# Constants of a transformer layer made on chip, one weight load issued later, the first projection and two GpSimd jobs moved

### What is the reference?

```python
imp = (gelu(x @ W1 + b1) @ W2 + b2)[..., 0]          # importance of each token
idx = sort(top_k(imp, 64))                           # 64 tokens kept per batch
k, v = split(x[idx] @ Wkv)                           # 4 key/value heads of 16
q = rope(x @ Wq); k = rope(k, idx)                   # 16 query heads of 16
scores = q @ k.T * 16 ** -0.5, masked where idx > position
out = (softmax(scores) * sigmoid(imp[idx])) @ v @ Wo
x = layernorm(x + out)
g, u = (x @ gate_w.T) * gate_s, (x @ up_w.T) * up_s  # 704 wide, ternary weights
x = layernorm(x + ((silu(g) * u) @ down_w.T) * down_s)
```

### Which lines change?

The array `const` is no longer loaded. GpSimd makes identity, bf16 identity, index row and head pattern with memset, iota and affine_select behind the landing of `early`; DVE writes ones, half masks and the ones columns of `vblk` before xT has landed. SP waits for `early` before it issues wqkv's load and all behind it. TensorE projects tile 0 before the transpose of batch 0's importances and before batch 1's first layer, after 9 warm-up products in place of 11. The gated half masks `gatem` are gone: `values` multiplies by the gate and by the half mask in one instruction. On GpSimd `values` of batch 1 and `norm1` of tiles 1 and 2 stand ahead of dw's low pieces.

```diff
 SyncE
             sp.dma_start(xT[:, :, seq(0)], xT_d[:, :, seq(0)]).then_inc(l_xT[0], 16)
+            sp.wait_ge(l_early, 16)
             sp.dma_start(wqkv[:, :, :], wqkv_d).then_inc(l_qkv, 16)
             sp.dma_start(xT[:, :, seq(1)], xT_d[:, :, seq(1)]).then_inc(l_xT[1], 16)
-            sp.dma_start(const[:, :], const_d).then_inc(l_const, 16)
 GpSimd, at the start
             pool.wait_ge(l_early, 16)
             pool.tensor_scalar(minus_b2[:, :], b2, -1.0, 1.0, ALU.mult, ALU.mult).then_inc(s_mb2, 1)
+            nc.gpsimd.memset(ident, 1.0).then_inc(s_ident, 1)
+            nc.gpsimd.memset(identb[:, :], 1.0).then_inc(s_identb, 1)
+            nc.gpsimd.memset(blk, SCALE).then_inc(s_blk, 1)
+            nc.gpsimd.affine_select(out=ident, in_=ident, pattern=[[-1, P]], compare_op=ALU.is_equal, ...)
+            nc.gpsimd.affine_select(out=identb[:, :], in_=identb[:, :], pattern=[[-1, P]], ...)
+            nc.gpsimd.iota(iota.rearrange("p (s k) -> p s k", s=COPIES), pattern=[[0, COPIES], [1, KS]], ...)
+            nc.gpsimd.affine_select(out=blk, in_=blk, pattern=[[-HD, HH]], compare_op=ALU.is_ge, ...)
+            nc.gpsimd.affine_select(out=blk, in_=blk, pattern=[[HD, HH]], compare_op=ALU.is_ge, ...)
             pool.wait_ge(s_xhi1, 1)
...
 GpSimd, after norm1(0)
-                if g <= DW_PIECES:
-                    low(dw_lo, dw, dw_hi, g - 1, DW_PIECES, s_dw_hi, s_dw_lo)
-                norm1(g)
-                if g == 1:
-                    values(pool, nc.gpsimd, 1)
+                if g == 1:
+                    values(pool, nc.gpsimd, 1)
+                norm1(g)
+                if g <= DW_PIECES:
+                    low(dw_lo, dw, dw_hi, g - 1, DW_PIECES, s_dw_hi, s_dw_lo)
 values(engine, ops, b)
-            engine.wait_ge(s_gatem, b + 1)
+            engine.wait_ge(s_half_of, 5)
+            engine.wait_ge(s_gate, b + 1)
             engine.wait_ge(s_sel, b + 1)
-                ops.tensor_scalar(vblk[:, b, :, j, 0:HD], v4, gatem[:, b, j:j + 1], None, ALU.mult).then_inc(s_vblk, 1)
+                ops.tensor_scalar(vblk[:, b, :, j, 0:HD], v4, gate_sel[:, b:b + 1], halfm[:, j:j + 1], ALU.mult, ALU.mult).then_inc(s_vblk, 1)
 ScalarE
             act.activation(xT_hi[:, :, seq(1)], xT[:, :, seq(1)], ACT.Copy).then_inc(s_xhi1, 1)
+            take_qkv(0)
             gelu(1)
-            for g in range(NT):
+            for g in range(1, NT):
                 take_qkv(g)
 VectorE, gates(b)
                 v.reciprocal(gate_sel[:, b:b + 1], eg1[:, b:b + 1]).then_inc(s_gate, 1)
-                dve.wait_ge(s_gate, b + 1)
-                v.tensor_scalar(gatem[:, b, :], halfm, gate_sel[:, b:b + 1], None, ALU.mult).then_inc(s_gatem, 1)
 VectorE, at the start
+            v.memset(ones, 1.0).then_inc(s_half_of, 1)
+            for copy in range(2):
+                here = slice(copy * KS, (copy + 1) * KS)
+                for half in range(2):
+                    v.memset(halfm[here, half:half + 1], float(half == copy)).then_inc(s_half_of, 1)
+                    v.memset(vblk[here, :, :, half, HD], float(half == copy)).then_inc(s_ones, 1)
             dve.wait_ge(l_xT[0], 16)
...
-            dve.wait_ge(l_const, 16)
-            for half in range(COPIES):
-                rows = slice(half * KS, (half + 1) * KS)
-                v.tensor_copy(identb[rows, :], ident[rows, rows]).then_inc(s_identb, 1)
-            for b in range(NB):
-                v.tensor_copy(vblk[:, b, :, :, HD], halfm.unsqueeze(1).to_broadcast([P, KVH, 2])).then_inc(s_ones, 1)
+            dve.wait_ge(s_iota, 1)
             v.tensor_copy(iota_psum, iota).then_inc(s_iotap, 1)
 TensorE
-            WARM_UP = 11
+            WARM_UP = 9
             for c in range(DC):
                 h_mm(0, c)
             imp_mm(0)
+            pe.wait_ge(s_wqkv_lo, 1)
+            pe.wait_ge(s_xlo, 1)
+            qkv_mm(0)
+            own_mm(0)
             h_mm(1, 0)
             h_mm(1, 1)
-            own_mm(0)
-            pe.wait_ge(s_wqkv_lo, 1)
-            pe.wait_ge(s_xlo, 1)
-            for g in range(NT - 1):
+            for g in range(1, NT - 1):
                 qkv_mm(g)
             select(0, 0)
```

More of the change, by code:

```diff
@@ L75, in layer_kernel @@
 def layer_kernel(nc, early_d, xT_d, x_d, wqkv_d, wo_d, gu_d, dw_d, ds_d,
-                 const_d, table_d, out_d):
+                 table_d, out_d):
     with ExitStack() as ctx:
@@ L125, in layer_kernel @@
         blk = const[:, BLK_AT:BLK_AT + HH]
-        identb = sb("identb", [P, KS], BF16)
+        identb = sb("identb", [P, P], BF16)
         hT = sb("hT", [P, NB, L // 2])
@@ L137, in layer_kernel @@
         sel = sb("sel", [P, NB, SELW])
-        gatem = sb("gatem", [P, NB, 2])
         ks = sb("ks", [P, NB, KVH, HD])
@@ L184, in layer_kernel @@
         l_xT = [sem(f"l_xT{b}") for b in range(NB)]
[L185 to L189, removed]
+        l_early, l_qkv, l_table, l_x, l_wo, l_gu, l_dw, l_ds = (
+            sem(n) for n in ("l_early", "l_qkv", "l_table", "l_x", "l_wo", "l_gu", "l_dw", "l_ds"))
+        names = """warm ident iota blk half_of xhi xlo xhi1 xlo1 wqkv_hi wqkv_lo gu_hi gu_lo dw_hi dw_lo lo_sum flagp flag order row identb ones eps half mb2 h hT impb imp ownp impc iotap rank S2 eg eg1 gate
+            qkv qraw qc qs qr qTp qT selp sel kc ks krep kT kblk vblk maskT
             scores nmax sh pr prTp prT pv rden o oTp oT wo y1 st1 mv1 ve1 rs1 nm1 x1 x1Tp x1T x1lo
@@ L192, in layer_kernel @@
         s = {n: sem("s_" + n) for n in names}
-        (s_warm, s_xhi, s_xlo, s_xhi1, s_xlo1, s_wqkv_hi, s_wqkv_lo, s_gu_hi, s_gu_lo, s_dw_hi, s_dw_lo, s_lo_sum, s_flagp, s_flag, s_order, s_row, s_identb, s_ones, s_eps, s_half, s_mb2, s_h, s_hT, s_impb, s_imp, s_ownp, s_impc, s_iotap, s_rank, s_S2, s_eg, s_eg1,
+        (s_warm, s_ident, s_iota, s_blk, s_half_of, s_xhi, s_xlo, s_xhi1, s_xlo1, s_wqkv_hi, s_wqkv_lo, s_gu_hi, s_gu_lo, s_dw_hi, s_dw_lo, s_lo_sum, s_flagp, s_flag, s_order, s_row, s_identb, s_ones, s_eps, s_half, s_mb2, s_h, s_hT, s_impb, s_imp, s_ownp, s_impc, s_iotap, s_rank, s_S2, s_eg, s_eg1,
          s_gate, s_qkv, s_qraw, s_qc, s_qs, s_qr, s_qTp, s_qT, s_selp, s_sel, s_kc, s_ks, s_krep, s_kT,
-         s_kblk, s_gatem, s_vblk, s_maskT, s_scores, s_nmax, s_sh, s_pr, s_prTp, s_prT, s_pv, s_rden, s_o,
+         s_kblk, s_vblk, s_maskT, s_scores, s_nmax, s_sh, s_pr, s_prTp, s_prT, s_pv, s_rden, s_o,
          s_oTp, s_oT, s_wo, s_y1, s_st1, s_mv1, s_ve1, s_rs1, s_nm1, s_x1, s_x1Tp, s_x1T, s_x1lo, s_gup, s_sil,
@@ L409, in pick @@
             def pick(c):
+                pool.wait_ge(s_iota, 1)
                 pool.wait_ge(s_rank, NT + c + 1)
@@ L422, in _ @@
             pool.tensor_scalar(minus_b2[:, :], b2, -1.0, 1.0, ALU.mult, ALU.mult).then_inc(s_mb2, 1)
+            nc.gpsimd.memset(ident, 1.0).then_inc(s_ident, 1)
+            nc.gpsimd.memset(identb[:, :], 1.0).then_inc(s_identb, 1)
+            nc.gpsimd.memset(blk, SCALE).then_inc(s_blk, 1)
+            pool.wait_ge(s_ident, 1)
+            nc.gpsimd.affine_select(out=ident, in_=ident, pattern=[[-1, P]], compare_op=ALU.is_equal, fill=0.0,
+                                    base=0, channel_multiplier=1).then_inc(s_ident, 1)
+            pool.wait_ge(s_identb, 1)
+            nc.gpsimd.affine_select(out=identb[:, :], in_=identb[:, :], pattern=[[-1, P]], compare_op=ALU.is_equal, fill=0.0,
+                                    base=0, channel_multiplier=1).then_inc(s_identb, 1)
+            nc.gpsimd.iota(iota.rearrange("p (s k) -> p s k", s=COPIES), pattern=[[0, COPIES], [1, KS]], base=0,
+                           channel_multiplier=0, allow_small_or_imprecise_dtypes=True).then_inc(s_iota, 1)
+            pool.wait_ge(s_blk, 1)
+            nc.gpsimd.affine_select(out=blk, in_=blk, pattern=[[-HD, HH]], compare_op=ALU.is_ge, fill=0.0,
+                                    base=0, channel_multiplier=1).then_inc(s_blk, 1)
+            pool.wait_ge(s_blk, 2)
+            nc.gpsimd.affine_select(out=blk, in_=blk, pattern=[[HD, HH]], compare_op=ALU.is_ge, fill=0.0,
+                                    base=HD - 1, channel_multiplier=-1).then_inc(s_blk, 1)
             pool.wait_ge(s_xhi1, 1)
@@ L670, in gates @@
                 v.reciprocal(gate_sel[:, b:b + 1], eg1[:, b:b + 1]).then_inc(s_gate, 1)
-                dve.wait_ge(s_gate, b + 1)
-                v.tensor_scalar(gatem[:, b, :], halfm, gate_sel[:, b:b + 1], None, ALU.mult).then_inc(s_gatem, 1)
             def key_blocks(b):
                 dve.wait_ge(s_kT, b + 1)
+                dve.wait_ge(s_blk, 3)
                 for c in range(DC):
@@ L890, in own_mm @@
             def own_mm(b):
-                pe.wait_ge(l_const, 16)
+                pe.wait_ge(s_ident, 2)
                 for c in range(NT):
@@ L965, in scores @@
                     mm(score_places(k)[:, q, :], maskT[rows, b, t * P:(t + 1) * P],
-                       identb[rows, :].unsqueeze(1).to_broadcast([KS, QH, KS]), start=True, stop=False)
```

(11 more changed lines are left out.)

### Where does the old version spend its time?

The page is one execution under the profiler, slowest core; times in us unless marked ns, Lnnn a source line. Parts: engine busy times, 40 slices in busy tenths (PEclk is TensorE's granted clock), DMA queues, the critical chain, the costliest instruction groups (busy, mean ns, idle before and its releaser), DMA issues.

```text
span 108.9 us, 2103 instructions
## 1 busy us (share of the span) xinstructions
PE 98.8 (91%) x657; PEld 78.9 (73%) x657; DVE 76.3 (70%) x185; ACT 67.2 (62%) x145; POOL 70.8 (65%) x111
## 2 busy tenths in 40 slices
PE   5949999999999999797999999999989999999910
PEld 2325998676887778584787889978868787899900
DVE  1059947768999999998477886175744684588882
ACT  5015557489949758494495556837475537786870
POOL 7200899999799999998935050506985444599830
PEclk9999999999999999999999999999999999999997
DMA  2999996000000000000000000000000000000334
GB/s 73 247 315 385 403 371 259 0 6 0 0 3 0 12 0 0 0 0 0 0 6 0 0 0 6 0 0 0 0 0 6 3 0 0 0 9 0 119 122 145
DMA packets 3899, 6.78 MB, mean 62 GB/s; under 512 B 1328, under 2 KB 2736, under 8 KB 3632
## 3 DMA queue, kind: packets, MB, share of 16 engines
q1 hardware_dynamic: 3744, 6.43, 17.2%
q10 hardware_dynamic: 144, 0.20, 0.7%
HBM read 5.59 MB, written 1.05 MB: 61 GB/s over the span
## 4 chain that ended last, share of the span: by engine, by line
PE 64%; DVE 9%; POOL 6%; issue 6%; ACT 6%; DMA 5%; POOLq 0%; DVEq 0%; ACTq 0%
PE bank L995 10%; PE bank L902 7%; PE bank L979 6%; PE twins L1041 6%; PE twins L1052 5%; DMA xT_mem<-xT_dram 5%; PE bank L1052 5%; PE bank L913 4%; PE twins L968 4%; PE bank L1041 4%; PE bank L1021 3%; PE twins L965 2%; PE bank L942 2%; PE twins L876 2%; DVE nmax L759 1%
## 5 line engine op out<-in xcount | busy, mean ns | idle before, releaser
L995 PE MATMUL bank<-vblk,prT 128*128 128x34 f32 x128 | 15.9, 269 | 1.3 <-ACT prT L566 0.8
L995 PEld LDWEIGHTS bank<-vblk,prT 128*128 128x128 f32 x128 | 15.6, 192 | 1.9 <-ACT prT L566 1.0
L290 DVE SCALAR_TENSOR_TENSOR sh<-twins,early,pr 128x512 f32<-128x512 f32 (+1 forms) x12 | 9.0, 750 | 11.2 <-ACT pr L500 11.0
L500 ACT ACTIVATE pr<-twins,early 128x512 f32<-128x512 f32 (+1 forms) x12 | 8.2, 685 | 9.5 <-PE twins L1052 9.5
L759 DVE TENSOR_REDUCE nmax<-twins 128x8 f32<-128x512 f32 x16 | 10.9, 683 | 3.7 <-PE twins L968 3.7
L406 POOL TENSOR_TENSOR hid_lo<-sh,hid_hi 128x512 fp32r<-128x512 f32 x7 | 9.0, 1291 | 6.1 <-ACT hid_hi L506 6.0
L1041 PE MATMUL twins<-xT_hi,gu_hi 128*128 128x512 f32 x44 | 12.7, 406 | 0.0
L566 ACT ACTIVATE prT<-bank 128x512 f32<-128x512 f32 x16 | 9.6, 598 | 4.3 <-PE bank L979 4.2
L1052 PE MATMUL twins<-xT_lo,gu_hi 128*128 128x512 f32 x44 | 12.0, 391 | 0.0
L590 ACT ACTIVATE pr<-sh 128x512 f32<-128x512 f32 x16 | 10.1, 631 | 3.0 <-DVE sh L763 2.8
L763 DVE TENSOR_TENSOR sh<-twins,nmax 128x512 f32<-128x512 f32 x16 | 11.1, 692 | 0.5
(11 more groups left out here) (132 smaller groups left out, 248.9 us busy)
## 6 DMA issues: line engine op xcount, KB each, us to landing
ffn_mem<-gu_dram SPq DMA_DIRECT2D x1, 1408.0 KB, 8.2
xT_mem<-xT_dram SPq DMA_DIRECT2D x2, 512.0 KB, 6.3
xT_mem<-x_dram SPq DMA_DIRECT2D x1, 1024.0 KB, 5.3
out_dram<-ffn_mem SPq DMA_DIRECT2D x8, 128.0 KB, 1.7
ffn_mem<-dw_dram SPq DMA_DIRECT2D x1, 768.0 KB, 9.6
wqkv<-wqkv_dram SPq DMA_DIRECT2D x1, 384.0 KB, 6.1
wo<-wo_dram SPq DMA_DIRECT2D x1, 256.0 KB, 6.8
early<-early_dram ACTq DMA_DIRECT2D x1, 199.0 KB, 2.6
```

Of the source, the lines that this page charges most:

```text
L290: nc.vector.scalar_tensor_tensor(out=hidf[0:rows, n % 3, :], in0=up, scalar=us[0:rows, i:i + 1], in1=sil[0:rows, n % 2, :], op0=ALU.mult, ...
L995: last = mm(pv_bank[:, at:at + 2 * (HD + 1)], prT[:, k % 3, j, :], vblk[:, g // NT, kv, :, :], start=True, stop=True)
```

### What were the times without the change?

| what | value |
|---|---|
| time, median of 3 (lowest to highest) | 110.13 us (109.98 to 110.51) |
| the profiled execution's own time | 110.63 us |
| its span | 108.9 us |
| granted TensorE clock over the span | 0.994 |
| PE busy | 98.8 us, 91% of the span |
| DVE busy | 76.3 us, 70% |
| POOL busy | 70.8 us, 65% |
| ACT busy | 67.2 us, 62% |
| first load of xT issued on SP, 512 KB | at 0.79 us |
| load of early on ACT's queue, 199 KB | 2.6 us from issue to landing |
| load of wqkv, 384 KB | 6.1 us from issue to landing |
| load of const, 133.5 KB | 6.7 us from issue to landing |

### Did it help?

New time over old: 0.9899, so faster.

The changed kernel takes 109.07 us (108.91 to 109.39, 4 executions), the kernel before 110.22 us beside it (109.98 to 110.51): a ratio of 0.9899 with a 95% interval of 0.9865 to 0.9932, or 1.15 us less. The profiled span went from 108.9 to 107.6 us. The prediction was 108.4 us, between 107.6 and 109.5, so the time lies within the range, 0.7 us above the forecast. Medians and ratios leave out an execution more than 1.5% above the fastest of its kernel; where there were such ones, their times are told with the run.

A forecast was written before the change was run, and what follows sets the result against it. TensorE was taken to bound the kernel, busy 98.8 of 108.9 us. Start 0.5, dropped product 0.5 and batch 1's values 0.7 summed to 1.7 us, so 110.13 becomes 108.4 us, between 107.6 and 109.5.

The forecast's parts named there:

- Values sooner: Before TensorE's product at 51.88 us: batch 1's values, ahead of dw's low piece, ready about 4 us sooner; 0.7 us taken.
- The low pieces come later, but the flag that needs them has room: At the flag on the low halves: dw's low pieces, moved back on GpSimd, cost nothing; no loss in the sum.
- The product gatem: In the middle, on DVE: dropping the 1.76 us product ends TensorE's 0.57 us wait behind its chain; 0.5 us taken.
- The start: xT lands about 1.1 us sooner, tile 0's projection begins near 8.9 us instead of 9.51; 0.5 us taken.
- The forecast's way to a slower kernel: wqkv's load, issued about 2 us later, lands near 9.6; projection begins at 11.2: 110.6 us; chance of slower 0.05.

### Why the forecast of 108.4 us held only within its range

The forecast was 1.7 us less; the change brought 1.15 us. **The main cause of the gain is one move in GpSimd's list: batch 1's gated values made ahead of dw's low piece and of norm1 of tile 1.** That move alone, in the kernel before, with the low pieces still ahead of norm1, took 109.17 us against 110.07 us, 0.90 us less (ratio 0.9917, interval 0.9890 to 0.9945), where the whole change measured 1.15 us. The rest of the change won time as well, and lost it again at one wait, the one before the flag that tells TensorE whether the low halves are needed.

By the traces the terms were 0.23 us for the start, 0.82 for the dropped product, 1.00 for the values and 0.79 us lost at the flag, against 0.5, 0.5, 0.7 and nothing in the forecast. That the sum stayed within the range is in part luck: two terms came out 0.3 us larger each, and made up for much of the loss that the forecast had left out.

The stretches below run between starts of `weigh`, TensorE's products of probabilities and values: there are 16 of these blocks, two for each tile, w0 to w15, and w8 is the first of batch 1. The low pieces of dw and gu are the low halves of the feed-forward weights, norm1 is the first layernorm of a tile, and gatem is the small product of gates and half masks on VectorE that the change drops.

**Values sooner, forecast 0.7 us: right in cause, and larger.** The profile named ScalarE's prT, the copy of the transposed probabilities, as what ended the 0.76 us before the first weighing of batch 1, but that copy was not what it waited for; vblk, the block of gated values that GpSimd writes, was. GpSimd's row ended 0.10 us before TensorE went on. The stretch from w6 to w8 went from 6.79 to 5.79 us, and with the values moved alone it was 5.87.

**"The low pieces come later, but the flag that needs them has room": this step failed.** The change also put norm1 of tiles 1 and 2 ahead of dw's two low pieces. The second piece then ended at 55.24 us. ScalarE sums it in program order ahead of an exponential and of the copy of x1's transpose, so all three were late, and TensorE stood idle for 0.55 us before the flag product. The sum itself was there in time, at 56.2 us, 1.4 us ahead of that product; the copy behind it was not. With the low pieces put ahead of norm1 again, and the values still first, the kernel took 108.22 us (0.9793 of before, where the change has 0.9899), and the stretch from w8 to w11 fell from 9.15 to 8.22 us. The forecast asked only whether the sum would reach the flag in time, and did not follow ScalarE's list from the sum to the work behind it. This cost is 0.93 us by these two traces. That is more than the 0.55 us by which the measured gain fell short of the forecast, since two other terms came out larger than forecast.

**The product gatem, forecast 0.5 us: the mechanism was right, the size depended on what came after.** Dropping it shortened the stretch from w3 to w6 by 0.82 us, more than the 0.57 us of idle time that the profile gave. But this is worth nothing without the values moved: with gatem gone and GpSimd's old order, TensorE arrived earlier and waited 1.60 us for the same vblk. From w3 to w8 that kernel took 16.24 us, the kernel before 16.29; its executions took 109.85 to 113.0 us against 110.47, and in the one that was profiled the clock fell behind the long wait. The sum of the forecast added terms that wait on one another. And the product need not go: put back beside the moved low pieces it took 0.23 us and the kernel 108.09 us, since there it got ahead of gu_lo, the low piece that GpSimd makes at that time. That rests on a few hundredths of a microsecond: moved to begin inside gu_lo, it took 1.33 us and ended with it, though TensorE lost only 0.15 us there.

**The start, forecast 0.5 us: mis-sized, 0.23 us to w3 by the trace.** The forecast had xT land 1.1 us sooner, an estimate for which it gave no working, and had the first projection begin at 8.9 us. Both came out (5.40 us in place of 6.54, and 8.89 us; wqkv landed at 6.9 us, 3.7 us from its issue), the exactness by luck: in the five traces with that start the projection began between 8.51 and 8.89 us. The gain did not reach the first selection in full. By TensorE's timeline the stretch began at 8.89 in place of 9.44 us, but the selection at 13.69 in place of 14.03, as the stretch between them grew from 4.59 to 4.80 us. It took 4.59 to 4.61 us in the three traces with all projections in one block, and 4.78 to 4.89 us in the five where tile 0's stands apart. With the old order of TensorE's work put back and the loads left, the kernel took 108.25 us against 108.22, ratios of 0.9800 and 0.9793, so the order makes no difference that could be measured.

The landing of xT also varies from trace to trace: with the old loads it was seen at 6.54 and at 6.08 us, and w3 began at 35.59 and 35.15 us; with the new loads it landed between 5.0 and 5.6 us, and five traces with the new order of TensorE's work have w3 between 34.89 and 35.36. So even the 0.23 us is not more than one trace differs from another. The start was not run alone in the kernel before, nor was the later issue of wqkv run apart from the dropped load of `const`: which of the two brought xT sooner is not shown.

**The other side.** The forecast's way to a slower kernel was that wqkv's load, issued later, would still take its 6.1 us. It took 3.7 us, and 3.0 to 3.7 us in the six traces with the new loads; it was issued 2.4 us behind xT's, where before it followed within 0.7 us.

### What carries over to other kernels?

When work is moved back in one engine's list, follow its result not only to the consumer that you have in mind but through everything that stands behind that consumer in its own list: here a sum that nobody needed yet held up an exponential and a copy. Waits in one chain don't add: take the later one away first, or the gain of the earlier one only makes the later wait longer. Where the profile names a releaser that had long been done, look at which operand the waiting instruction reads and when its writer ended.

### What did the runs show of the hardware?

**A product of two columns on VectorE can last as long as a GpSimd operation beside it.** It took 1.76 and 1.75 us in two traces where it began 0.04 us ahead of gu_lo by the records, 1.33 us where it began 0.38 us behind gu_lo's start (both ended within 0.03 us of each other), and 0.23 us where it began 0.08 us ahead. The Trainium skill, "SBUF — State Buffer", "Who interferes with whom", says that `tensor_scalar` on VectorE can need the port pair that it shares with GpSimd, and that the one that comes second waits for the whole instruction of the other. The traces agree, the 1.33 us most plainly. In the two traces with 0.04 us the product waited though its record starts first, so a difference as small as that doesn't tell who came first.

**One wait of 1.6 us can cost the clock.** With GpSimd's old order in the changed kernel TensorE stood idle 1.60 us before the first weighing of batch 1, in the one execution that was profiled. It went on at 51.13 us, and the granted clock, 1.00 up to 52 us, read 0.50 to 0.52 from there to 55 us and 0.77 to 56 us; scores that take 0.60 us took 1.06 us. In the kernel before, with 0.76 us idle at the same place, it stayed at 1.00. One of the four executions with the long wait took only 109.85 us, at a mean clock of 0.987, so the fall need not come each time. The Trainium skill, "TensorE: Matmul & The Clock Gate", "What's actually happening", describes two states, 1.2 GHz for a cold engine and 2.4 GHz for a busy one; the slowed scores agree with the lower one.

**Products at the start last longer than the same ones later.** The first layer took 1.56 us where it began at 5.53 us, in the kernel after, single products up to 687 ns; at 6.67 us, in the kernel before, it took 1.08 us, products of 379 to 430 ns. The warm-up products had taken 608 to 634 ns, and 380 ns at the last of the kernel before. The early start does not decide it alone: in other traces of the changed loads the layer took 1.44 to 1.95 us from 5.24 to 5.31 us, but 1.08 us from 5.74 us, and also from 5.15 us, where the last warm-up product had already taken 379 ns. The granted clock reads 1.00 throughout, so the rows don't give the reason. In the kernel after it cost nothing in the end, as wqkv's low half was ready at 8.84 us and the importances' product ended at 8.85.
